# Another order of the work on every engine of a fused attention and FFN kernel, and a rotation whose sine half is multiplied in place

## Chip, core and metric

The kernel runs on one core of one Trainium2 chip. The metric is the device time of one execution in microseconds (us), as the median of the runs shown. A core has five engines that run side by side, each with its own list of instructions in a fixed order: PE (TensorE, the matrix products), DVE (VectorE), ACT (ScalarE), POOL (GpSimd) and SP (SyncE, which here only issues DMAs). They meet through semaphores: an instruction that waits for one stops everything behind it on its own engine.

## What is computed

The reference takes x of shape (4, 1024, 128). It first adds one full attention layer (width 128, keys over all 1024 tokens) behind a modulated layer norm, then a stack of six layers, and adds the result to x, scaled by a gate. Each layer of the stack is local attention followed by a gated FFN:

```python
for i in range(DEPTH):
    x = attn_layer(shift_tokens(x), Wqkv[i], q_scale[i], k_scale[i], Wo[i]) + x
    x = ffn_layer(shift_tokens(x), ln_g[i], ln_b[i], W1[i], b1[i], W2[i], b2[i]) + x
```

`attn_layer` projects to q, k and v (16 heads of width 64), normalises q and k to unit length and multiplies them by gains, rotates them (`q * cos * scale + rotate_half(q) * sin * scale`, and k with the inverse scale), and lets each window of 32 tokens attend to itself and the window before. `rotate_half` swaps the two halves of a head, the first with a minus sign. `ffn_layer` is a layer norm, a product to 2 x 341 columns, a times gelu(gate), and a product back to 128.

## The kernel before

The first stage, up to about 200 us, is the full attention layer; the change does not touch it. The rest is one software pipeline over 384 units. A unit is one tile of 128 tokens and 8 of the 16 heads, so a layer has 64 units (`UNITS`), two for each of its 32 tiles. An FFN block covers 512 tokens, hence 8 units (`UNROLL`), and there are 48 blocks.

Every engine runs a loop `for step in range(STEPS + 3 * UNROLL)` whose body is a list of calls written out by hand. A call such as `scores(step - 3)` issues the instructions of unit `step - 3`; the number is the lag of that stage. `block_at(step, 2)` gives the FFN block whose third step this is: it answers in one step of eight, and the second argument is called the place below. The order of the calls in the body is the order of the engine's instructions, and the only order that exists: steps of different engines are tied by semaphores alone.

What one unit goes through, with the line of the trace:

- PE: `projection(n, 0)` makes q in bank 0 of PSUM and `projection(n, 1)` makes k in bank 1, each three products of 128x512 (L853, as is `value_projection`, v in bank 5). fp32 values are split in a high and a low part, so three products stand for one.
- ACT: `square` (L609) of q and k. DVE: `rotation(n, 0)` and `rotation(n, 1)` (L1228 to L1230) multiply q and k by the cosine table into `rcos` and by the sine table into `rsin`; two instructions of 256 columns put the halves where `rotate_half` wants them. `square_sum` (L1201) and `guarded` (L1210) give the squared lengths, `inverse_norm` on ACT (L589, L592) the inverse lengths.
- POOL: `rotated` (L440) adds `rcos` and `rsin` into `qks`, and `normed` (L448) multiplies by the inverse length into `qkr`.
- PE: `turn_q` (L890) transposes q into bank 2, ACT's `q_turned` (L617) copies it out, `turn_k` (L898) and `k_turned` (L642, L643) do the same for k. `scores` (L878) makes 64 small products, in bank 3, onto a mask that ACT's `mask_seeded` (L652) has put there.
- DVE `row_maximum` (L1258) and `below_maximum` (L1266), ACT `exponential` (L661), DVE `probability_sum` and `inverse_sum`, POOL `probabilities` (L476): the softmax. PE `turn_probabilities` (L911) transposes it in bank 4, ACT `probabilities_turned` (L624) copies it to `probT`.
- PE `attend` (L937) makes 64 small products of `probT` with v in banks 6 and 7. v was copied to `vtok` by ACT's `values` (L632) and moved by 32 tokens into `vsh` by two DMAs of SP (`values_shifted`). ACT's `attended` (L582) copies the result to `aoT`.
- Every second unit PE's `output` (L953, 16 products in bank 5, the bank of v) multiplies by Wo, and DVE's `residual` (L1238) adds the input.

An FFN block adds on PE `ffn_tokens` (L965), `ffn_features` (L983), `ffn_gate_products` (L999), `ffn_values` (L1010) and `ffn_down` (L1022), in banks 4, 6 and 7, with their partners on the other engines: `ffn_statistics`, `ffn_normed`, `ffn_gated`, `ffn_out` on DVE, `ffn_inverse`, `ffn_affine`, `ffn_high`, `ffn_gates`, `gated_high` on ACT, `ffn_low` (L461) and `gated_low` (L469) on POOL. Bank 4 is shared by the transposed probabilities and four FFN stages, so these wait for `pts_ready`, which counts the copies to `probT`.

SP fetches the shifted input of four units at a time with `x_half` (L305, L306, tile `xsh`); ACT's `x_high` (L602) and POOL's `x_low` (L428) split it. At a layer's end SP also fetches the next layer's weights, six sections of 512 KB (`section_renewed`, L273), and the rotation tables, in the order of its own loop; ACT fetches the FFN's weights.

A wait is written so:

```python
def need(eng, what, value):
    if value > 0:
        eng.wait_ge(s[what], value)
```

## Time and profile before

| | |
|---|---|
| time, median of 3 runs | 3194.32 us (3193.43 to 3195.56) |
| the profiled execution's own time | 3188.01 us |
| its span, first to last instruction | 3186.2 us |
| mean granted TensorE clock | 0.994 of full speed |
| busy: PE | 3118.0 us, 98% |
| busy: PE weight loads (PEld) | 2601.3 us, 82% |
| busy: DVE | 2708.1 us, 85% |
| busy: ACT | 2524.1 us, 79% |
| busy: POOL | 2425.9 us, 76% |

Busy time is the union of an engine's instructions; on PE they overlap, and their ends are modelled, so starts say more than durations there. In a timeline a row is a run of like instructions: its start in us, how long it lasts to the end of the last one, the engine, the line, the operation, what it writes and reads, and their number. Behind it in brackets stands how long the engine sat idle before the row, and what released it. On the other engines consecutive instructions also overlap by some 0.1 us, so the distance of two starts is what one costs.

### The profile page before, as it was taken

Reading aid. Unit: us, or ns where it says so; the run is one execution under the profiler, and the core shown is the slowest. Engines: PE = TensorE matmul, PEld = TensorE weight load, DVE = VectorE, ACT = ScalarE, POOL = GpSimd, SP = SyncE. Lnnn points to the kernel's source line nnn. Section 1 sums busy time; section 2 is a strip of 40 time slices with the busy share of each in tenths; the row PEclk is TensorE's granted clock in tenths of the full one; section 3 lists DMA queues with packets and bytes.
Section 4 is the critical chain, followed back from the end, with each engine's and each line's share of the span. In section 5 each row is a group of like instructions: output and inputs, shape, how many; then the busy total and the mean of one; then the engine's idle time right before and its main releaser. Section 6 shows DMA issues by size and latency. Waiting matters only on the chain. (4 is left out here: it accounts for less than half of the span.)

```text
span 3186.2 us, 151118 instructions
## 1 busy us (share of the span) xinstructions
PE 3118.0 (98%) x63141; PEld 2601.3 (82%) x63141; DVE 2708.1 (85%) x6367; ACT 2524.1 (79%) x5242; POOL 2425.9 (76%) x1513
## 2 busy tenths in 40 slices
PE   8979999999999999999999999999999999999996
PEld 6768888888888888888888888888888888888885
DVE  6779888888888888888888888888888888888883
ACT  4458888878888888888888888888888888888884
POOL 4558877777877788777787877777878777887773
PEclk9999999999999999999999999999999999999998
DMA  4621111131111132111131111122111132121111
GB/s 165 215 92 47 47 51 43 51 100 54 44 46 51 42 104 58 43 46 50 46 100 54 51 44 43 51 89 66 49 46 44 43 91 70 43 58 46 50 53 29
DMA packets 109717, 200.09 MB, mean 63 GB/s; under 512 B 19184, under 2 KB 39920, under 8 KB 108272
## 3 DMA queue, kind: packets, MB, share of 16 engines
q1 hardware_dynamic: 107024, 185.17, 19.5%
q8 instruction: 503, 8.24, 1.1%
q10 hardware_dynamic: 2016, 5.25, 0.6%
q14 instruction: 174, 1.43, 0.2%
HBM read 41.45 MB, written 23.07 MB: 20 GB/s over the span
## 5 line engine op out<-in xcount | busy, mean ns | idle before, releaser
L440 POOL TENSOR_TENSOR qks<-work 128x1024 f32<-128x1024 f32 x384 | 910.8, 2372 | 488.5 <-DVE work L1230 469.8
L853 PE MATMUL psum<-wparts,xhi 128*128 128x512 f32 x2304 | 783.7, 421 | 11.9 <-POOL xlo L428 6.9
L448 POOL TENSOR_TENSOR qkr<-qks,rnorm 128x1024 f32<-128x1024 f32 x384 | 732.1, 1907 | 0.2
L1228 DVE TENSOR_TENSOR work<-psum,rot 128x512 f32<-128x512 f32 x768 | 522.4, 680 | 21.7 <-POOL qks L440 17.2
L609 ACT ACTIVATE sq<-psum 128x512 f32<-128x512 f32 x768 | 454.9, 592 | 104.4 <-PE psum L853 76.8
L1201 DVE TENSOR_REDUCE ssq<-sq 128x8 f32<-128x512 f32 x768 | 474.0, 653 | 0.0
L853 PE MATMUL psum<-wparts,xlo 128*128 128x512 f32 x1152 | 455.6, 395 | 0.0
L937 PEld LDWEIGHTS psum<-probT,vsh 64*64 64x64 f32 x12288 | 325.9, 134 | 139.9 <-issue 139.4
L853 PEld LDWEIGHTS psum<-wparts,xhi 128*128 128x128 f32 x2304 | 384.5, 191 | 62.4 <-DVE work L1230 7.5
L878 PE MATMUL psum<-kT,qTs 64*32 64x64 f32 x24576 | 421.7, 218 | 2.0 <-issue 2.0
L878 PEld LDWEIGHTS psum<-kT,qTs 64*32 64x32 f32 x24576 | 359.6, 107 | 67.7 <-issue 66.7
L476 POOL TENSOR_TENSOR probn<-prob,psumr 128x512 f32<-128x512 f32 x384 | 401.4, 1045 | 5.9 <-PE psum L911 5.9
L937 PE MATMUL psum<-probT,vsh 64*64 64x32 f32 x12288 | 391.3, 222 | 1.8 <-issue 1.8
L937 PE MATMUL psum<-probT,vtok 64*64 64x32 f32 x12288 | 383.2, 219 | 0.0
L953 PE MATMUL psum<-aoT,wo 128*128 128x128 f32 x3072 | 375.9, 276 | 0.7 <-ACT aoT L582 0.7
L953 PEld LDWEIGHTS psum<-aoT,wo 128*128 128x128 f32 x3072 | 359.5, 192 | 0.9 <-ACT aoT L582 0.8
L937 PEld LDWEIGHTS psum<-probT,vtok 64*64 64x64 f32 x12288 | 328.0, 135 | 0.0
L1229 DVE TENSOR_TENSOR work<-psum,rot 128x256 f32<-128x256 f32 x768 | 316.9, 413 | 0.0
L1230 DVE TENSOR_TENSOR work<-psum,rot 128x256 f32<-128x256 f32 x768 | 316.5, 412 | 0.0
L1258 DVE TENSOR_REDUCE nmax<-psum 128x8 f32<-128x512 f32 x384 | 262.8, 684 | 48.9 <-PE psum L878 48.7
L582 ACT ACTIVATE aoT<-psum 128x512 f32<-128x512 f32 x384 | 227.9, 593 | 91.0 <-PE psum L937 91.0
L652 ACT ACTIVATE psum<-mask 128x512 f32<-128x512 bf16 x384 | 230.5, 600 | 67.3 <-DVE sdiff L1266 64.5
(150 smaller groups left out, 6088.2 us busy)
## 6 DMA issues: line engine op xcount, KB each, us to landing
vsh<-vtok SPq DMA_DIRECT2D x384, 192.0 KB, 2.4
vsh<-vtok SPq DMA_DIRECT2D x384, 64.0 KB, 2.5
wsplit<-wstage SPq DMA_DIRECT2D x15, 1024.0 KB, 6.4
wparts<-wsplit SPq DMA_DIRECT2D x30, 512.0 KB, 3.8
xsh<-xs_in SPq DMA_DIRECT2D x192, 64.0 KB, 2.1
ff_x<-x_mid SPq DMA_DIRECT2D x96, 128.0 KB, 2.4
wraw<-Wqkv_dram SPq DMA_DIRECT2D x18, 512.0 KB, 4.2
rsplit<-rstage SPq DMA_DIRECT2D x5, 1024.0 KB, 3.8
```

What stands on the lines that cost most here:

```text
L440: pool.tensor_tensor(qks[:, :, :], rcos, rsin, ALU.add).then_inc(s["add_ready"], 1)
L448: pool.tensor_tensor(qkr[:, n % 2, :, :], qks[:, :, :], rnorm[:, :].unsqueeze(2).to_broadcast([P, 2 * OCT, DH]), ALU.mult).then_inc(s["qkr ...
L476: pool.tensor_tensor(probn[:, :, :], prob[:, n % 2, :, :], psumr[:, n % 2, 1, :].unsqueeze(2).to_broadcast([P, OCT, KEYS]), ALU.mult).then ...
L609: act.activation(sq[:, w * OCT:(w + 1) * OCT, :], bank[w].rearrange("p (h n) -> p h n", n=DH), ACT.Square).then_inc(s[("sqq_ready", "sqk_r ...
L853: mm = pe.matmul(out, xparts[xp][:, ti, :], wparts[:, SECTION_AT[w, oc], wp_, :], start=(k == 0), stop=(k == 2))
L878: mm = pe.matmul(bank[3][row:row + WIN, c:c + KEYS], qTs[r * 64:r * 64 + 64, n % 2, a, w * WIN:w * WIN + WIN], kT[r * 64:r * 64 + 64, oc * ...
L937: mm = pe.matmul(bank[6 + wh][r * 64:r * 64 + 64, a * 64 + w2 * WIN:a * 64 + w2 * WIN + WIN], vwin[w2][wh * 64:wh * 64 + 64, tp, oc, (2 * ...
L953: mm = pe.matmul(bank[5][:, 0:P], wo[:, k, :], aoT[:, tp, k, :], start=(k == 0), stop=(k == HEADS // 2 - 1))
L1201: dve.tensor_reduce(ssq[:, w * OCT:(w + 1) * OCT, 0], sq[:, w * OCT:(w + 1) * OCT, :], AX.X, ALU.add).then_inc(s[("ssq_ready", "ssk_ready" ...
L1228: dve.tensor_tensor(rc, x3, table(0, 0, DH), ALU.mult)
L1229: dve.tensor_tensor(rs[:, :, 0:H], x3[:, :, H:DH], table(1, 0, H), ALU.mult)
L1230: dve.tensor_tensor(rs[:, :, H:DH], x3[:, :, 0:H], table(1, H, H), ALU.mult).then_inc(s[("rotq_ready", "rotk_ready")[w]], 1)
```

## The change

Nothing is computed that was not computed before, and no buffer or bank is added. Three things change: the order of the calls in the loops of PE, DVE, ACT and POOL; some lags (v one step later on PE, `exponential` on ACT, `normed` and `rotated` on POOL, `guarded` and `row_maximum` on DVE by one, the FFN's features and gates and their partners by one place), with the waits and the two DMAs for v's weights that follow from them; and the rotation. There DVE multiplies q and k by the sine table in place, in one instruction of 512 columns, and POOL's add swaps the halves, in two instructions of half the size. The signs in the sine table and the gains move accordingly.

```diff
@@ @@ SP's loop
-                section_renewed(renewed_at(step, 2), SECTION_AT[2, 0])
-                section_renewed(renewed_at(step, 3), SECTION_AT[2, 1])
+                section_renewed(renewed_at(step, 3), SECTION_AT[2, 0])
+                section_renewed(renewed_at(step, 4), SECTION_AT[2, 1])
...
@@ @@ POOL
-                pool.tensor_tensor(qks[:, :, :], rcos, rsin, ALU.add).then_inc(s["add_ready"], 1)
+                H = DH // 2
+                pool.tensor_tensor(qks[:, :, 0:H], rcos[:, :, 0:H], rsin[:, :, H:DH], ALU.add)
+                pool.tensor_tensor(qks[:, :, H:DH], rcos[:, :, H:DH], rsin[:, :, 0:H], ALU.add).then_inc(s["add_ready"], 1)
...
                 ffn_weights_low(entered_at(step, 16))
-                gated_low(block_at(step, 5))
+                normed(step - 5)
+                gated_low(block_at(step, 6))
+                rotated(step - 4)
+                x_low(step - 2)
                 ffn_low(block_at(step, 4))
                 probabilities(step - 8)
-                x_low(step - 2)
-                normed(step - 4)
-                rotated(step - 3)
...
@@ @@ ACT
+                exponential(step - 5)
+                x_high(step)
+                ffn_gates(block_at(step, 3))
                 values(step - 5)
+                ffn_affine(block_at(step, 2))
+                square(step - 1, 0)
+                ffn_high(block_at(step, 2))
+                probabilities_turned(step - 7)
+                q_turned(step - 3)
+                inverse_norm(step - 2)
+                square(step - 1, 1)
+                mask_seeded(step - 3)
                 gated_high(block_at(step, 3))
-                probabilities_turned(step - 7)
-                ffn_high(block_at(step, 2))
-                square(step - 1, 0)
-                inverse_norm(step - 2)
-                q_turned(step - 3)
                 ffn_inverse(block_at(step, 1))
-                x_high(step)
-                mask_seeded(step - 3)
-                square(step - 1, 1)
                 attended(step - 7)
                 k_turned(step - 3)
-                ffn_gates(block_at(step, 2))
-                ffn_affine(block_at(step, 1))
-                exponential(step - 4)
...
@@ @@ PE
-                need(pe, "pts_ready", min(step - 5, STEPS))
+                need(pe, "pts_ready", min(step - 6, STEPS))
...
+                value_projection(step - 4)
+                ffn_gate_products(block_at(step, 2), step)
                 projection(step, 0)
+                ffn_features(block_at(step, 1), step)
+                scores(step - 3)
                 ffn_values(block_at(step, 2))
                 turn_probabilities(step - 6, (block_at(step, 1), "f_xnT", lambda b: b + 1), (block_at(step, 2), "f_u", lambda b: b * CH + 1),
                                    (block_at(step, 4), "f_out", lambda b: b + 1), (last_block_at(step, 5), "yo_ready", lambda k: k + 1))
-                scores(step - 3)
+                turn_q(step - 2)
+                projection(step, 1)
                 ffn_tokens(block_at(step, 0), step)
-                turn_q(step - 2)
                 output(step - 7)
-                projection(step, 1)
+                ffn_down(block_at(step, 3), step)
                 attend(step - 6, block_at(step, 2))
                 turn_k(step - 2)
-                ffn_features(block_at(step, 0), step)
                 turned_back(last_block_at(step, 4), step)
-                ffn_down(block_at(step, 3), step)
-                ffn_gate_products(block_at(step, 1), step)
-                value_projection(step - 3)
...
@@ @@ DVE
-                dve.tensor_tensor(rs[:, :, 0:H], x3[:, :, H:DH], table(1, 0, H), ALU.mult)
-                dve.tensor_tensor(rs[:, :, H:DH], x3[:, :, 0:H], table(1, H, H), ALU.mult).then_inc(s[("rotq_ready", "rotk_ready")[w]], 1)
+                dve.tensor_tensor(rs, x3, table(1, 0, DH), ALU.mult).then_inc(s[("rotq_ready", "rotk_ready")[w]], 1)
...
+                probability_sum(step - 6)
+                ffn_gated(block_at(step, 4))
+                row_maximum(step - 5)
+                guarded(step - 3)
+                added(last_block_at(step, 6))
+                inverse_sum(step - 6)
+                below_maximum(step - 5)
                 ffn_statistics(block_at(step, 2))
-                below_maximum(step - 5)
+                rotation(step - 2, 0)
                 residual(step - 9)
-                ffn_normed(block_at(step, 2))
-                rotation(step - 2, 0)
-                probability_sum(step - 6)
-                added(last_block_at(step, 6))
                 ffn_out(block_at(step, 5))
                 scaled(last_block_at(step, 5))
+                ffn_normed(block_at(step, 2))
                 rotation(step - 2, 1)
-                inverse_sum(step - 6)
                 square_sum(step - 2, 0)
-                ffn_gated(block_at(step, 3))
                 square_sum(step - 2, 1)
-                guarded(step - 2)
-                row_maximum(step - 4)
```

The wait on `pts_ready` moves from `step - 5` to `step - 6` in `ffn_features` and `ffn_gate_products`, which now stand ahead of the step's own transposed probabilities; in `ffn_gate_products` the wait on `aot_ready` moves in the same way.

How the rows stand on PE, the engine with the most work, in a step at place 0 of an FFN block, from v's product to the first product with V. Line 853 is a projection (855 after the change), `probn` the turn of the probabilities, `kT,qTs` the scores, `ff_x` the FFN's tokens, `qkr` the turn of q, `aoT,wo` the output product. A row that stands for 32 products is one of 64 in the trace. Before:

```order
L853 MATMUL psum<-wparts,xhi 128x512 x2
L853 MATMUL psum<-wparts,xlo 128x512
L853 MATMUL psum<-wparts,xhi 128x512 x2
L853 MATMUL psum<-wparts,xlo 128x512
L911 MATMUL psum<-ident,probn 128x128 x4
L878 MATMUL psum<-kT,qTs 32x64 x32
L965 MATMUL psum<-ident,ff_x 128x128 x4
L890 MATMUL psum<-ident,qkr 128x128 x4
L953 MATMUL psum<-aoT,wo 128x128 x8
L853 MATMUL psum<-wparts,xhi 128x512 x2
L853 MATMUL psum<-wparts,xlo 128x512
L937 MATMUL psum<-probT,vsh 64x32 x4
```

And now:

```order
L855 MATMUL psum<-wparts,xhi 128x512 x2
L855 MATMUL psum<-wparts,xlo 128x512
L855 MATMUL psum<-wparts,xhi 128x512 x2
L855 MATMUL psum<-wparts,xlo 128x512
L880 MATMUL psum<-kT,qTs 32x64 x32
L913 MATMUL psum<-ident,probn 128x128 x4
L892 MATMUL psum<-ident,qkr 128x128 x4
L855 MATMUL psum<-wparts,xhi 128x512 x2
L855 MATMUL psum<-wparts,xlo 128x512
L967 MATMUL psum<-ident,ff_x 128x128 x4
L955 MATMUL psum<-aoT,wo 128x128 x8
L939 MATMUL psum<-probT,vsh 64x32 x4
```

The scores have moved ahead of the turn of the probabilities, directly behind q's products, and the k products (the last pair of L855) stand ahead of the tokens and the output product, which now comes last before the products with V. So the turn of the probabilities, which used to have the scores, the turn of q, often the output and k behind it before the products with V need its copy, now has the turn of q and k behind it in a step without output.

The other place is ACT, which copies what PE makes, in a step in which it also splits the input (`xhi<-xsh`), with the semaphores each instruction waits for. Before, from the copy of the turned k on:

```order
L643 ACTIVATE kT<-psum 128x4x128 [waits trk_ready]
L661 ACTIVATE prob<-sdiff 128x512 [waits pn_ready,sub_ready]
L632 ACTIVATE vtok<-psum 128x512 [waits vsh_in1,vp_ready]
L624 ACTIVATE probT<-psum 128x512 [waits pv_ready,pt_ready]
L609 ACTIVATE sq<-psum 128x512 [waits ssq_ready,projq_ready]
L589 ACTIVATE lnss<-ssg 128x16 [waits sg_ready]
L592 ACTIVATE rnorm<-lnss 128x16 [waits qkr_ready,ln_ready]
L617 ACTIVATE qTs<-psum 128x512 [waits sim_ready,trq_ready]
L602 ACTIVATE xhi<-xsh 128x256 [waits vp_ready,xsh_in0]
L652 ACTIVATE psum<-mask 128x512 [waits sub_ready]
L609 ACTIVATE sq<-psum 128x512 [waits ssk_ready,projk_ready]
```

And now, from the same copy on:

```order
L645 ACTIVATE kT<-psum 128x4x128 [waits trk_ready]
L663 ACTIVATE prob<-sdiff 128x512 [waits pn_ready,sub_ready]
L604 ACTIVATE xhi<-xsh 128x256 [waits vp_ready,xsh_in0]
L634 ACTIVATE vtok<-psum 128x512 [waits vsh_in1,vp_ready]
L611 ACTIVATE sq<-psum 128x512 [waits ssq_ready,projq_ready]
L626 ACTIVATE probT<-psum 128x512 [waits pv_ready,pt_ready]
L619 ACTIVATE qTs<-psum 128x512 [waits sim_ready,trq_ready]
L591 ACTIVATE lnss<-ssg 128x16 [waits sg_ready]
L594 ACTIVATE rnorm<-lnss 128x16 [waits qkr_ready,ln_ready]
L611 ACTIVATE sq<-psum 128x512 [waits ssk_ready,projk_ready]
```

The split of the input, which waits for a DMA, stood behind the copy of the turned q; it now stands near the front, ahead of the copy of v, the square of q, the copy `probT` and all the rest of the step.

## Rows read from the trace of the kernel before

**Rows 1.** Page, part 1: busy time of each engine, share of the span, instructions
```profile
PE 3118.0 (98%) x63141; PEld 2601.3 (82%) x63141; DVE 2708.1 (85%) x6367; ACT 2524.1 (79%) x5242; POOL 2425.9 (76%) x1513
```

**Rows 2.** Stretch, us, busy: PE, PEld, DVE, ACT, POOL; PEclk, DMA share, GB/s
```profile
300.00:3100.00 2800.00, 2793.81 (x59019) 2332.52 (x59018) 2446.26 (x5681) 2322.26 (x4852) 2218.45 (x1378) 1.00 0.20 56
3100.00:3186.00 86.00, 61.53 (x1080) 49.06 (x1078) 35.78 (x88) 41.91 (x77) 30.23 (x22) 0.85 0.13 35
```

**Rows 3.** Timeline of PE, a plain step: start, us, line, operation, count
```profile
1512.55 0.71 PE L853 MATMUL psum<-wparts,xhi 128*128 128x512 f32 x2
...
1513.79 0.40 PE L853 MATMUL psum<-wparts,xlo 128*128 128x512 f32 x1
1514.03 0.60 PE L911 MATMUL psum<-ident,probn 128*128 128x128 f32 x4
1514.56 1.10 PE L878 MATMUL psum<-kT,qTs 64*32 64x64 f32 x64
1515.59 0.65 PE L890 MATMUL psum<-ident,qkr 128*128 128x128 f32 x4
1516.00 0.71 PE L853 MATMUL psum<-wparts,xhi 128*128 128x512 f32 x2
1516.55 0.39 PE L853 MATMUL psum<-wparts,xlo 128*128 128x512 f32 x1
1516.87 0.32 PE L937 MATMUL psum<-probT,vsh 64*64 64x32 f32 x8
...
1518.35 0.71 PE L853 MATMUL psum<-wparts,xhi 128*128 128x512 f32 x2
```

**Rows 4.** Timeline of PE, transposes of q behind those of the tokens
```profile
1521.88 0.60 PE L890 MATMUL psum<-ident,qkr 128*128 128x128 f32 x4
1522.32 0.94 PE L953 MATMUL psum<-aoT,wo 128*128 128x128 f32 x7
```

**Rows 5.** Timelines of PE and of POOL before the gate products
```profile
1532.25 0.66 PE L898 MATMUL psum<-ident,qkr 128*128 128x128 f32 x4
1532.83 0.71 PE L999 MATMUL psum<-ff_hi,wff 128*128 128x512 f32 x2
...
1531.45 1.28 POOL L461 TENSOR_TENSOR ff_lo<-ff_n,ff_hi 128x512 fp32r<-128x512 f32 x1
```

**Rows 6.** Timelines of PE, SP's queue, ACT and PE at layer boundaries
```profile
2122.44 0.39 PE L853 MATMUL psum<-wparts,xlo 128*128 128x512 f32 x1
...
2119.98 3.21 SPq L273 DMA_DIRECT2D wparts<-wsplit  x2
...
2123.84 0.60 SPq L306 DMA_DIRECT2D xsh<-xs_in  x1
...
2129.52 0.42 ACT L602 ACTIVATE xhi<-xsh 128x256 fp32r<-128x256 f32 x1 [0.95 <-DMA xsh<-xs_in]
...
2166.61 0.72 PE L853 MATMUL psum<-wparts,xhi 128*128 128x512 f32 x2 [0.98 <-POOL xlo L428]
```

**Rows 7.** Timeline of ACT in the plain step above
```profile
1514.67 0.60 ACT L624 ACTIVATE probT<-psum 128x512 f32<-128x512 f32 x1 [0.24 <-PE psum L911]
1515.16 0.59 ACT L609 ACTIVATE sq<-psum 128x512 f32<-128x512 f32 x1
```

**Rows 8.** Timelines of ACT and of PE: who waits for the copy probT
```profile
3113.88 0.62 ACT L624 ACTIVATE probT<-psum 128x512 f32<-128x512 f32 x1
...
3114.64 0.63 PE L965 MATMUL psum<-ident,ff_x 128*128 128x128 f32 x4 [0.15 <-ACT probT L624]
```

**Rows 9.** Groups of DVE and POOL by form: busy us, mean ns, idle before
```profile
L1228 DVE TENSOR_TENSOR work<-psum,rot 128x512 f32<-128x512 f32 x768 | 522.4, 680 | 21.7 <-POOL qks L440 17.2 <-ACT sq L609 4.3
...
L1229 DVE TENSOR_TENSOR work<-psum,rot 128x256 f32<-128x256 f32 x768 | 316.9, 413 | 0.0
...
L440 POOL TENSOR_TENSOR qks<-work 128x1024 f32<-128x1024 f32 x384 | 910.8, 2372 | 488.5 <-DVE work L1230 469.8 <-POOL qkr L448 18.7
```

**Rows 10.** Timeline of PE in the tail: a turn that waits for FFN output
```profile
3143.01 0.63 PE L911 MATMUL psum<-ident,probn 128*128 128x128 f32 x4 [0.93 <-DVE xs_in L1309]
```

More of the change, by code:

```diff
@@ L991, in ffn_gate_products @@
                 pe.wait_ge(s["f_xl"], b + 1)
-                need(pe, "pts_ready", min(step - 5, STEPS))
+                need(pe, "pts_ready", min(step - 6, STEPS))
                 for ch in range(CH):
@@ L996, in ffn_gate_products @@
                         need(pe, "f_u", b * CH)
-                        need(pe, "aot_ready", min(step - 5, STEPS))
+                        need(pe, "aot_ready", min(step - 6, STEPS))
                     for k, (xp, wp_) in enumerate(PARTS):
@@ L1364, in rotary_tables @@
         tab[:, 0, n, :] = np.concatenate([cos * m, cos * m], -1)
[L1365 removed]
+        tab[:, 1, n, :] = np.concatenate([sin * m, -sin * m], -1)
     return np.ascontiguousarray(tab.reshape(TPB, P, 2, 2, DH).transpose(1, 0, 2, 3, 4))
@@ L1382 @@
     gain = _np.stack([a["q_scale"], a["k_scale"]], 1)
-    swapped = _np.concatenate([gain[..., DH // 2:], gain[..., :DH // 2]], -1)
     data = {
@@ L1393 @@
         "b1_cols": b1.reshape(2, CH, P, DEPTH).transpose(2, 3, 0, 1),
-        "gains": _np.stack([gain, swapped], 1).reshape(1, -1),
+        "gains": _np.stack([gain, gain], 1).reshape(1, -1),
         "c_t": inputs["L0_c"].T,
```

2 lines of the change are left out of this document (removed).

## Prediction

> **What bounds the kernel now.** I read the page's busy times first. PE is busy for 98% of the span, the next engine, DVE, for 85% [rows 1]. Ends on PE are modelled, so this alone proves little; I read the stretches next. From 300 to 3100 us PE shows 6.2 us without work in 2800, at full clock throughout, and only in the last 86 us does it stand idle for 24.5 us [rows 2]. Then PE's timeline: in a plain step (no output product, no FFN) PE goes from one product to the next at a distance that its size sets, 0.24 us for 512 columns, and comes round after 5.80 us [rows 3]. So PE is the bound, with its own instructions and not with waits. The change removes no instruction from PE. What it can win is what PE waits for, plus what it loses where two kinds of product meet.
>
> How much is that? Most of it is hidden in two places. The gate products start 0.58 us after the turned k, where a turn between small and large products takes 0.41 (1515.59 to 1516.00 in the plain step): they wait 0.17 us. POOL's `ff_lo`, their input, ends at 1532.73 and they start 0.10 later [rows 3, 5]. That is there in each of the 48 blocks: 8.2 us. The rest is in the 6.2 us of visible idleness, of which one kind comes again at layer boundaries: the input split waits for its DMA, ACT with it, and PE for the split, 0.98 us at 2166.61 [rows 6]. Together some 14 us, 0.45% of the time. More a new order can't win in the loop.
>
> **The change, part by part.** Sum against the profiled execution, 3188.0 us. It lies 6.3 us below the median of the runs, 3194.3; I add that at the end.
>
> *The gates.* Counted from the q product of the features' step, the gate products stood behind q, the turn of the probabilities, the scores, the turn of q, k, V's products and the turn of k: 0.70 + 0.53 + 1.03 + 0.41 + 0.87 + 1.48 = 5.0 us [rows 3]. Now the features (0.44) and v (0.78) lie between as well: 6.2. `ff_lo` stays on POOL behind the same add, which waits for DVE's rotation of the preceding unit, at about the same distance from q as before; it should be 1 us early: -8.2 us. Bounds: -8.2 and 0.
>
> *Waits at the layer boundaries and for qkr.* Of the visible 6.2 us I take 4 as gone, since the output, the tokens and the `qkr` turn stand later or have more slack; one stall of 2 us that nothing explains stays: -4. Bounds: -6 and 0.
>
> *Meetings of large and small products.* The products with V start 0.32 us after k's last, 0.08 more than the usual 0.24 [rows 3]. The scores start 0.53 us after four transposes begin, where such a group behind another costs 0.44: 0.09 more [rows 3, 4]. The scores now follow q, a large product (0.08 for 0.09, 384 times, -4 us), and in every second step V's products follow the output, a small one like a transpose (0.09 for 0.08, 192 times, +2 us): -2 us; bounds -4 and +4, as these are hundredths. The Trainium skill has a rule on this, in TensorEngine Tiling (Array Packing), Key Properties: changing the tiling mode drains the engine. By that rule a switch would wait for the end of what runs, 0.40 us after the start of a large product, so 0.16 more in place of 0.08; the sum would be 384 times 0.08, +31 us, if transposes cost no more than now. The trace shows that large product and switch already, at k, with its 0.08, and the row decides.
>
> *The sine in place.* DVE drops two instructions of 0.41 us for one of 0.68, twice per unit. They overlap by some 0.1, so it gains about 0.1 us per unit, and loses nothing [rows 9]. It is not the bound: 0. POOL gets two halves for one add of 2.37 us. The nearest row of 512 columns, `ff_lo`, takes 1.28 us, so two take 2.56, +0.19 per unit at most, and 0 at least [rows 5, 9]. POOL was busy 2218 of 2800 us [rows 2]; some 0.19 x 366 = 70 us more make it 82%. What hides it: `qkr` is not read before the next step but one. If that cover were gone, it would cost up to 0.19 per unit, 73 us. I take 0.
>
> *The copy `probT`.* Here the new order is tighter. In a plain step the turn of the probabilities used to start 2.84 us before the products with V (1514.03 to 1516.87). Now between them lie the turns themselves (0.49), the turn of q (0.36 before a large product) and k (0.87): 1.72 us. ACT starts its copy 0.64 us after the turn starts, and needs 0.60 [rows 3, 7]; PE follows 0.14 after such a copy's end, as where the tokens waited for it (3114.50 to 3114.64) [rows 8]. That is 1.38 us: PE does not wait, with 0.34 us to spare, provided that ACT is free. It should be, since the instruction ahead is now the square of q, whose product ended before the scores, over 1 us earlier: 0. In steps with output or down products there is 1.7 us more. In the step of the features, bank 4 has to be read by `ffn_affine` while the scores run, which just fits, and at layer starts the FFN weights' split stands ahead of `probT`: +1 together (0 to +3).
>
> *The input split at the layer boundary.* This is where the change adds a wait. `x_high` needs the DMA into `xsh`; behind it on ACT are now the copy of v, the square of q, and `probT`, for which PE waits. At a boundary SP issues two weight sections first, the second when the last k product of the old weights is done. The trace has k's last product at 2122.44, `xsh` issued at 2123.84, landed as ACT starts at 2129.52, 7.1 us after k [rows 6]. In the new order (v first) that k product starts 4.0 us into its step, by the distances of rows 3; the DMA lands at 11.1. The step is 7.6 us long, and ACT arrives at `x_high` some 1.4 us into the next, at 9.0. From 11.1 it needs 0.42, 0.48, 0.48, 0.60 and the 0.14 until PE goes on at 13.2, and V's products would have been due 4.3 us into the plain step, at 11.9: PE waits 1.3 us, at five boundaries: +6.5. Bounds: 0 (ACT had to wait only 0.95 us in a later place, and a quicker landing hides it all) and +16.5 (3.3 us each, if the DMA lands, as in the trace, 9.5 us after the first section, which SP now issues 3.7 us into the step, close to the second). The second `xsh` after a boundary falls into the step of the down products, which cover it.
>
> *Start and end.* In the last 86 us units wait for FFN stages in bank 4, 0.93 us once [rows 10], and the last FFN block is one chain that keeps its length. I take -1; bounds -4 and +3.
>
> Sum: -8.2 - 4 - 2 + 0 + 0 + 1 + 6.5 - 1 = -7.7, say -8: 3180 for the profiled execution, **3186 us** for the median.
>
> **The rivals.**
>
> *ACT late at `probT` (slower).* Place: the three plain steps of each block, 144 in all. What decides is whether ACT is free within 0.34 us of the turn's end. If it is one instruction late, about 0.5 us (the distance 1514.67 to 1515.16 [rows 7]), PE waits 0.15 to 0.2 us, and the lateness feeds the next step, since ACT has some ten copies in 5.8 us; at 0.2 us x 144 = +29 the median is 3215. For it: ACT's calls are packed more closely around the turns than before. Against it: ACT was idle for 0.24 us ahead of this copy, behind its earlier neighbours. Chance 0.13.
>
> *The boundaries give it all back (same).* With 3.3 us at each of five, +16.5 in place of +6.5, the sum is +2 and the median 3196; with 2.6 it is about -1.5 and 3193. The late `x_high` is then seen, and the gates' gain too. Chance 0.2.
>
> *Everything goes (faster by more).* The DMA lands in time, and the tail shortens by 4: -8.2 - 6 - 4 + 1 = -17, median 3177. Chance 0.17.
>
> *PE has room (faster by far).* The mechanism would be that weight loads overlap better in the new order, and the products' distance itself shrinks: at 0.01 us per large product, nine per unit, 35 us, median 3159. The Trainium skill, Perfetto Trace Analysis, Identifying the Most-Contended Engine, says that a busy PE is a poor measure and that the share of weight loads should be taken; here that is 82%, not 98% [rows 1], which would leave room. Against it stands the steady distance of rows 3. Chance 0.03.
>
> *The change doesn't do what it says (same).* The gates may find another input late, `f_u` or the mask, for 0.1 to 0.2 us per block, and keep their 8 us: 3194. Chance 0.08.
>
> **How the numbers follow.** What is left, 0.39, is the forecast, 3186, and with it 0.17 and 0.03 are faster by over 0.2% (6.4 us, about what a measurement of this kernel can tell from none). The forecast's own range, 3180 to 3192, reaches over that bound (3187.9) for about a tenth of its weight: faster 0.39 x 0.9 + 0.2 = 0.55. Same: 0.04 + 0.2 + 0.08 less 0.04 for boundaries that cost yet more, 0.28. Slower: 0.13 + 0.04 = 0.17. The range of 8 in 10 leaves out the late ACT (0.13) and the room on PE (0.03): 3174 to 3201, where the low end is all the gains with some unseen ones, and the high end boundaries and `ffn_affine` at their upper bounds with no gain in the tail.
>
> **What would show it.** Right: PE's gate products start 0.41 us or less after what stands ahead of them would end, with no wait for `ff_lo`; the plain step still takes 5.80 us; ACT's idle time for `xsh` at boundaries stays or grows, and V's products show a wait there; DVE's busy time falls by some 100 us, POOL's rises by up to 73. Wrong: a plain step of 5.9 us or more, with ACT's `probT` not idle before its start; PE's idle time from 300 to 3100 well above 10 us; or 0.23 us in place of 0.24 for a large product.

## The result, and the profile after

The changed kernel takes 3241.55 us (median of 4 runs, 3240.07 to 3242.66), the kernel before 3193.88 in the runs beside it (4 runs, 3186.4 to 3195.56). The ratio is 1.0161, 95% interval 1.0149 to 1.0173: **slower by 1.6%**, some 50 us (the two medians alone give 47.7 us, 1.5%), where 3186 was forecast and 3201 was the upper end of the range.

The page's busy times, as in [rows 1]:

```profile
PE 3133.0 (97%) x63141; PEld 2634.2 (81%) x63141; DVE 2621.6 (81%) x5599; ACT 2447.0 (76%) x5242; POOL 2494.7 (77%) x1897
```

DVE is down by 86.5 us and POOL up by 68.8, near the forecast sizes, though for DVE only about half of it comes from the rotation (see below). PE shows 15 us more busy time for the same instructions. The two stretches, with the columns of [rows 2]:

```profile
300.00:3100.00 2800.00, 2761.19 (x58040) 2324.34 (x58032) 2322.52 (x4865) 2208.79 (x4769) 2246.10 (x1714) 0.99 0.19 55
3100.00:3238.00 138.00, 112.08 (x2133) 92.19 (x2127) 77.96 (x171) 82.00 (x164) 70.35 (x54) 0.92 0.13 36
```

From 300 to 3100 us PE now stands without work for 38.8 us, where it was 6.2, and the mean clock is 0.99. Idle time well above 10 us there was one of the forecast's own signs of being wrong. Who made it wait, from the list of waits over the same stretch (line that waited, what released it: us in total, times, longest):

```profile
PE psum L892 <- POOL qkr L450: 16.0, 5, 3.2
PE psum L855 <- DVE x_mid L1238: 14.7, 5, 2.9
PE psum L939 <- issue: 5.9, 4, 2.0
PE psum L1024 <- ACT probT L626: 1.4, 5, 0.4
```

The first two lines are nearly all of it, and neither was in the forecast. Five waits for `qkr` lie where a layer's FFN weights are split; they end at 773, 1265, 1762, 2258 and 2751 us. A sixth of the same length, for the first layer, ends at 281 us, ahead of this list. Five for `x_mid` lie in the last layer, one in each block from 2813 us on; a sixth ends at 3146 us, behind the end of this list. Take POOL, ACT and PE at the first place (timelines, columns as in [rows 3]):

```profile
762.76 1.05 POOL L478 TENSOR_TENSOR probn<-prob,psumr 128x512 f32<-128x512 f32 x1
768.71 2.44 POOL L457 TENSOR_TENSOR wff<-wff_raw,wff 128x1066 fp32r<-128x1066 f32 x1 [4.90 <-ACT wff L719]
771.11 1.90 POOL L450 TENSOR_TENSOR qkr<-qks,rnorm 128x1024 f32<-128x1024 f32 x1
```

```profile
767.53 1.09 ACT L719 ACTIVATE wff<-wff_raw 128x1066 fp32r<-128x1066 f32 x1
```

```profile
769.21 0.66 PE L913 MATMUL psum<-ident,probn 128*128 128x128 f32 x4
773.06 0.66 PE L892 MATMUL psum<-ident,qkr 128*128 128x128 f32 x4 [3.20 <-POOL qkr L450]
...
774.36 0.32 PE L939 MATMUL psum<-probT,vsh 64*64 64x32 f32 x8
774.49 0.32 PE L939 MATMUL psum<-probT,vtok 64*64 64x32 f32 x8
...
774.80 0.44 PE L939 MATMUL psum<-probT,vtok 64*64 64x32 f32 x8
775.02 0.44 PE L939 MATMUL psum<-probT,vsh 64*64 64x32 f32 x8
```

POOL has ended its products with the reciprocal at 763.8 and goes on to the low part of the weights (L457). That needs ACT's high part (L719), which ACT makes only at the start of its step 14, so POOL stands idle for 4.9 us. Behind L457 stands `normed` (`qkr`), and PE's turn of q waits for it, 3.20 us. Then something else shows: the small products with V, whose groups of eight are 0.13 us apart at the start (774.36 to 774.49), come 0.22 apart from 774.80 on. The stretches around it, PEclk being the column behind the counts:

```profile
760.00:770.00 10.00, 9.86 (x236) 8.21 (x234) 7.72 (x16) 7.44 (x17) 4.93 (x5) 1.00 0.10 30
773.50:778.00 4.50, 4.50 (x76) 3.82 (x75) 2.21 (x4) 3.31 (x9) 4.50 (x4) 0.63 0.00 0
778.00:788.00 10.00, 10.00 (x237) 8.52 (x237) 8.35 (x17) 6.88 (x15) 8.76 (x8) 1.00 0.27 70
```

The granted clock was full before the wait, and its mean is 0.63 in the 4.5 us behind it: for 3.4 of these it is at the lower of its two levels, 1.2 of 2.4 GHz. The same wait does not always do this. Behind the first layer's the clock stays full:

```profile
281.23 0.66 PE L892 MATMUL psum<-ident,qkr 128*128 128x128 f32 x4 [3.20 <-POOL qkr L450]
```

```profile
281.00:295.00 14.00, 13.40 (x312) 11.05 (x313) 10.26 (x20) 10.11 (x23) 13.17 (x11) 1.00 0.20 50
```

The other place is DVE and PE in the last layer:

```profile
2810.42 0.69 DVE L1325 TENSOR_TENSOR yout<-psum,xtok 128x512 f32<-128x512 f32 x1 [3.25 <-PE psum L976]
...
2811.69 0.68 DVE L1229 TENSOR_TENSOR work<-psum,rot 128x512 f32<-128x512 f32 x1
...
2812.89 0.28 DVE L1238 TENSOR_TENSOR x_mid<-psum,xs_in 128x128 f32<-128x128 f32 x1
```

```profile
2809.78 0.60 PE L976 MATMUL psum<-ident,yT 128*128 128x128 f32 x4
2813.31 1.19 PE L855 MATMUL psum<-wparts,xhi 128*128 128x512 f32 x2 [2.94 <-DVE x_mid L1238]
```

`added` (L1325, the output's last sum) waits 3.25 us for the turned-back output, which PE makes at 2809.78. Behind it stand the rotation of q and the residual (L1238, `x_mid`), and PE's v, next in its list, waits for that: 2.94 us. Again two products of 512 columns then take 1.0 us instead of 0.55 (2813.31 to 2814.30 in the trace). In the kernel before, `added` stood behind the residual.

A third wait is the one that was forecast. ACT waits for the input's DMA at a layer boundary, copies `probT` at 1648.58 only, and PE waits for it (its releaser is not shown, "issue"):

```profile
1647.31 0.42 ACT L604 ACTIVATE xhi<-xsh 128x256 fp32r<-128x256 f32 x1 [3.00 <-DMA xsh<-xs_in]
```

```profile
1649.28 0.32 PE L939 MATMUL psum<-probT,vsh 64*64 64x32 f32 x8 [1.98 <-issue]
```

### The profile page after: what moved, and what is told of

The parts are those of the page before. It is cut to its first block, busy times and chain, and to the rows that moved or that the text cites. A ratio compares the mean times of both kernels' runs of the same rounds, so it can differ in the third digit from the quotient of the medians.

```text
span 3238.2 us, 150734 instructions
## 1 busy us (share of the span) xinstructions
PE 3133.0 (97%) x63141; PEld 2634.2 (81%) x63141; DVE 2621.6 (81%) x5599; ACT 2447.0 (76%) x5242; POOL 2494.7 (77%) x1897
## 4 chain that ended last, share of the span: by engine, by line
PE 85%; POOL 2%; issue 2%; ACT 1%; DVE 1%; DMA 1%; SPq 0%; POOLq 0%; DVEq 0%; ACTq 0%
PE psum L855 24%; PE psum L939 12%; PE psum L880 12%; PE psum L955 10%; PE psum L900 7%; PE psum L913 6%; PE psum L892 5%; PE psum L1001 3%; PE psum L1012 3%; PE psum L1024 3%; DMA xsh<-xs_in 1%; POOL qkr L450 1%; PE psum L967 1%; PE psum L985 1%; POOL wff L457 0%
## 5 line engine op out<-in xcount | busy, mean ns | idle before, releaser
L855 PE MATMUL psum<-wparts,xhi 128*128 128x512 f32 x2304 | 800.8, 429 | 28.1 <-DVE x_mid L1238 17.6
L441 POOL TENSOR_TENSOR qks<-work 128x512 f32<-128x512 f32 x384 | 492.4, 1282 | 313.0 <-DVE work L1230 280.8
L1229 DVE TENSOR_TENSOR work<-psum,rot 128x512 f32<-128x512 f32 x768 | 521.4, 679 | 101.5 <-POOL qks L442 93.4
L1230 DVE TENSOR_TENSOR work<-psum,rot 128x512 f32<-128x512 f32 x768 | 521.5, 679 | 0.0
L442 POOL TENSOR_TENSOR qks<-work 128x512 f32<-128x512 f32 x384 | 491.3, 1279 | 0.0
L1203 DVE TENSOR_REDUCE ssq<-sq 128x8 f32<-128x512 f32 x768 | 486.4, 674 | 0.0
L855 PE MATMUL psum<-wparts,xlo 128*128 128x512 f32 x1152 | 460.3, 400 | 0.0
L855 PEld LDWEIGHTS psum<-wparts,xhi 128*128 128x128 f32 x2304 | 382.5, 193 | 70.7 <-issue 18.8
L626 ACT ACTIVATE probT<-psum 128x512 f32<-128x512 f32 x384 | 230.0, 599 | 221.8 <-PE psum L913 221.4
L955 PEld LDWEIGHTS psum<-aoT,wo 128*128 128x128 f32 x3072 | 370.0, 192 | 13.7 <-ACT aoT L584 1.2
```

Of the source, the lines that this page charges most:

```text
L441: pool.tensor_tensor(qks[:, :, 0:H], rcos[:, :, 0:H], rsin[:, :, H:DH], ALU.add)
L442: pool.tensor_tensor(qks[:, :, H:DH], rcos[:, :, H:DH], rsin[:, :, 0:H], ALU.add).then_inc(s["add_ready"], 1)
L855: mm = pe.matmul(out, xparts[xp][:, ti, :], wparts[:, SECTION_AT[w, oc], wp_, :], start=(k == 0), stop=(k == 2))
L955: mm = pe.matmul(bank[5][:, 0:P], wo[:, k, :], aoT[:, tp, k, :], start=(k == 0), stop=(k == HEADS // 2 - 1))
L1203: dve.tensor_reduce(ssq[:, w * OCT:(w + 1) * OCT, 0], sq[:, w * OCT:(w + 1) * OCT, :], AX.X, ALU.add).then_inc(s[("ssq_ready", "ssk_ready" ...
L1229: dve.tensor_tensor(rc, x3, table(0, 0, DH), ALU.mult)
```

## Experiments

Theory A: two calls stand too early for their inputs, `ffn_weights_low` on POOL and `added` on DVE; each wait is passed on to PE, and a stretch at the lower clock follows it. Theory B: the engines are simply too full in the new order, or the waits move elsewhere. Theory C: the lower clock comes from the new mix of products, not from the waits.

**The weights' low part one step later** (`e1_weights`, on the changed kernel)

```diff
-                ffn_weights_low(entered_at(step, 16))
+                ffn_weights_low(entered_at(step, 17))
```

> The changed kernel, with POOL's low part of the FFN weights one step later (place 17 in place of 16). Theory A (two calls stand too early in the new order, each wait of 3 us is followed by a stretch at the low clock): POOL's idle time before this split (29.5 us over six layers) goes, with it PE's waits for qkr at the turn of q (3.2 us at five places) and the low clock right behind them. 4.4 to 5.9 us per layer start, five or six of them: 3241.5 - 28 = 3214 (3210 to 3219). Theory B (POOL is simply too full in the new order, since the add is now two instructions): the wait comes back one step later with the same size, 3238 to 3243. Theory C (the low clock comes from the new mix of products and not from waits): PE's waits go, the stretches at half clock at 775, 1266, 1761, 2259 and 2751 us stay, 3225 (only 16 us of waits gone).

Measured 3209.02 us (3202.76 to 3211.04), ratio to the kernel before 1.0057 (1.0040 to 1.0074), so 33 us of the 51 are gone, by the difference of the ratios. A had said 3210 to 3219, 1 us above this; the first layer's wait, which was in that range only at its lower end, is among what is gone. The runs scatter by some 8 us here; the two profiled executions, 3238.2 and 3209.2, are 29 us apart. The list of waits has no `qkr` left, and no stretch at the lower clock is left at any of the five places: C falls here, B too.

```profile
PE psum L855 <- DVE x_mid L1238: 14.7, 5, 2.9
```

**`added` behind the residual** (`e2_added`, on the changed kernel)

```diff
-                added(last_block_at(step, 6))
                 inverse_sum(step - 6)
...
                 residual(step - 9)
+                added(last_block_at(step, 6))
```

> The changed kernel, with DVE's last addition (yout) behind the residual in place of ahead of the softmax's reciprocal. Theory A: in the last layer's blocks 41 to 46 PE no longer waits for x_mid behind the turned-back output, and the low clock behind these waits goes: 5.6 + 4.5 + 5.7 + 4.5 + 5.8 + 4.1 = 30 us, 3241.5 - 30 = 3211 (3208 to 3216). Theory B (the wait for the turned-back output is only moved): the rotation of k behind it is late by 1 us, and PE's turns wait instead; half of it stays, about 3226. Theory C (clock from the mix of products): the 2.9 us waits go, 15 to 17 us, low clock stays, 3225.

Measured 3213.27 us, ratio 1.0072 (1.0057 to 1.0087): 28 us gone, within A's 3208 to 3216. The wait for `x_mid` has gone from the list, and the lower clock with it from the last layer's blocks. Behind the unchanged waits for `qkr` the clock was lower for longer here, up to 10.2 us at a time, and also behind the first layer's.

```profile
PE psum L892 <- POOL qkr L450: 16.0, 5, 3.2
```

**Both** (`e3_both`)

> Both edits together. Theory A: they are independent, 28 + 30: 3241.5 - 58 = 3184 (3180 to 3190), below the 3193.9 of the kernel before, and no half clock from 300 to 3100 us but for the one at 2147 us behind the input split. Theory B: 3225 to 3240. Theory C: 3210.

Measured 3176.25 us (3174.96 to 3179.86), ratio 0.9956 (0.9939 to 0.9972): under the kernel before by 13 us, and further down than 3180. Both effects together are 65 us (1.0161 - 0.9956 = 0.0205), the two alone 33 + 28 = 61; within the intervals they add up, and from 300 to 3100 us no stretch at the lower clock is left. What is left is the forecast wait at the boundaries, now first in the list:

```profile
PE psum L939 <- issue: 5.9, 5, 1.6
PE psum L1024 <- ACT probT L626: 1.3, 3, 0.7
```

**Both, and the input's split put back** (`e4_both_split`)

```diff
@@ @@ ACT
-                x_high(step)
                 ffn_gates(block_at(step, 3))
...
                 inverse_norm(step - 2)
+                x_high(step)
                 square(step - 1, 1)
@@ @@ POOL
-                x_low(step - 2)
                 ffn_low(block_at(step, 4))
                 probabilities(step - 8)
+                x_low(step - 2)
```

> Both edits, and the split of the input back to where it stood in the kernel before: on ACT behind the inverse lengths and ahead of k's square, on POOL last. Theory A: the wait for xsh no longer stands ahead of v's copy and probT; the excess of 1.2, 2.05, 1.7, 1.2 us (and 2.5 with the low clock at 2147) before the products with V goes, and up to 1 us for the low part comes back at four places: 4 to 8 us under the run with both edits, about 3178 (3174 to 3183). Rival: the split is late for POOL, the low part waits there, and v's or q's product at the layer's start takes the loss back: within 2 us of the run with both edits.

Measured 3168.62 us (3166.96 to 3171.58), ratio 0.9934 (0.9919 to 0.9949), 7.6 us under `e3_both`: within the 4 to 8 expected of the step, though the time itself is under the expected 3174 to 3183, as that of `e3_both` was under its range. From 300 to 3100 us PE stands without work for 1.9 us in all. This is the best version: 21 us under the kernel before, 0.66%.

```profile
PE psum L880 <- issue: 1.6, 2, 1.0
```

```profile
300.00:3100.00 2800.00, 2798.06 (x59404) 2359.01 (x59404) 2375.86 (x4980) 2255.07 (x4878) 2296.24 (x1753) 1.00 0.20 56
```

**Only ACT's part put back** (`e9_split_act_only`: the edit above without POOL's half)

> As e4, but only ACT's split of the input is put back (ahead of k's square); POOL's low part of it stays where the change put it, ahead of ff_lo and of the products with the reciprocal. Theory A (ACT's wait for xsh ahead of probT is the cost): the time of e4, 3168.6 (3166 to 3172). Rival (POOL then stands in wait for ACT's part at the layer boundaries, with probabilities and qkr behind it): part of the gain is lost, 3172 to 3178, and PE shows waits for qkr or pT at boundaries.

Measured 3171.10 us (3170.03 to 3173.64), ratio 0.9940 (0.9926 to 0.9955), not to be told from `e4_both_split`. No wait for `qkr` shows on PE. So ACT's wait ahead of `probT` was the cost, and POOL's place does not matter within what these runs can tell.

**The weights' wait mended from the other side** (`e8_act_split_13`: `added` as in `e2_added`, POOL as changed)

```diff
-                ffn_weights_high(entered_at(step, 14))
+                ffn_weights_high(entered_at(step, 13))
```

> The changed kernel with DVE's last addition behind the residual, as in e2 and e3; here the FFN weights' wait is mended from the other side: ACT makes the high part one step earlier (13 in place of 14), POOL's low part stays where the change put it. Theory A (what costs is that POOL arrives before ACT's part is made): POOL finds it ready, and the time is that of e3, 3176 (3172 to 3182). Rival (POOL's 2.4 us at this point are what delays qkr, ready or not): PE still waits some 1 us at the turn of q at five layer starts, or ACT's own instruction of 1.1 us delays probT there: 3185 or more. Second rival: ACT waits for the last down product of the layer or the DMA of the weights, and all of ACT stands: 3200 or more.

Measured 3178.88 us (3175.57 to 3182.82), ratio 0.9962 (0.9948 to 0.9976): that of `e3_both`. POOL's 2.44 us ahead of `qkr` cost nothing when its input is there. What cost was the meeting of the two engines, not POOL's load.

**In reverse: the kernel before with `added` first in its step** (`e7_before_added_early`)

> The kernel before, with only DVE's last addition (yout) moved ahead of all else in its step. Theory A (waits behind a call that stands too early): it waits for the turned-back output until 2847.5 us in the time of the trace of before, sdiff and x_mid follow, x_mid ends at 2849.1 in place of 2845.1, and PE's v, due at 2847.2, waits 1.9 us in six blocks; with what a low clock behind such waits adds, 12 to 30 us slower, ratio 1.004 to 1.009. Theory B (the loss needs the rest of the new order, which has less slack): under 6 us slower, ratio under 1.002.

Measured 3210.20 us, ratio 1.0059 (1.0044 to 1.0074), some 19 us slower, inside A's 12 to 30 and far from B. PE's waits for `x_mid`, in the six blocks, come to 1.67 us each, those for the rotation behind it (L1230) to 0.2:

```profile
PE psum L853 <- DVE x_mid L1238: 10.0, 6, 1.7
```

This run shows more. The waits are alike, but the blocks are not: measured from the tokens' product of one block to the next, they take 3.97, 2.57, 3.97, 3.89, 2.59 and 3.94 us longer than in the kernel before. The stretches of 10 us behind the six waits, in the same order:

```profile
2786.00:2796.00 10.00, 8.45 (x153) 6.60 (x154) 9.14 (x21) 7.25 (x17) 5.22 (x3) 0.83 0.10 29
2851.00:2861.00 10.00, 8.11 (x160) 6.16 (x159) 9.80 (x22) 7.70 (x18) 5.19 (x3) 1.00 0.10 29
2916.00:2926.00 10.00, 9.09 (x155) 7.09 (x156) 9.13 (x21) 8.00 (x18) 5.22 (x3) 0.83 0.11 30
2981.00:2991.00 10.00, 8.68 (x154) 6.77 (x155) 9.23 (x21) 7.57 (x18) 5.22 (x3) 0.83 0.09 28
3046.00:3056.00 10.00, 8.37 (x169) 6.31 (x173) 9.88 (x23) 8.02 (x19) 5.24 (x3) 1.00 0.10 29
3110.00:3120.00 10.00, 8.40 (x152) 6.58 (x153) 9.13 (x21) 7.26 (x17) 5.22 (x3) 0.83 0.10 28
```

Where the mean is 0.83 the clock was at the lower level for 3.4 us, four times; twice, with 1.00, it did not fall. The loss is 3.94 us on average with such a stretch and 2.58 without: one of them costs **1.36 us**. The same wait of PE, at the same place of the program, was followed by it or not. (Of the 2.58, the start of v is late by 1.93, and q behind it, which waits for the rotation, adds some 0.5.) The changed kernel gives a second reading: measured in the same way, its blocks in the last layer take 67.1 us where the clock was lower for 6.8 us and 65.9 where it was for 3.4, so the second stretch cost 1.2.

**ff_lo later, by one instruction and by a step** (`e10_lo_one_later`, `e11_lo_next_step`, on `e4_both_split`)

```diff
@@ @@ e10, POOL
-                ffn_low(block_at(step, 4))
                 probabilities(step - 8)
+                ffn_low(block_at(step, 4))
@@ @@ e11, POOL
                 normed(step - 5)
+                ffn_low(block_at(step, 5))
...
-                ffn_low(block_at(step, 4))
```

> As e4, with POOL's ff_lo behind the products with the reciprocal, 1.05 us later in each block. It tests the prediction's term for the gates: there ff_lo ends 1.26 us before the gate products start, so nothing may change: 3168.6 (3165 to 3173). Rival (other inputs and the margin of the semaphore make the slack smaller than 1.05 us): 0.1 to 0.3 us in each of 48 blocks, 3174 to 3184.

> As e4, with POOL's ff_lo behind the next step's qkr, some 4.1 us later in each block, so that it ends 2.9 us after the gate products are due. It measures what a regular wait costs beyond itself. Waits alone: 48 x 2.9 = 139 us, 3308. Theory A (a wait of this size is mostly followed by a stretch at the low clock, which costs 1.3 us for each 3.4 us of it, as the blocks of the run with the early addition show): 62 to 125 us on top, 3370 to 3430, and the mean granted clock falls to 0.95 or so. Theory B (the clock follows rare waits only, or the neighbouring work takes the wait up): under 3320, clock above 0.985.

The first takes 3169.34 us (ratio 0.9930, 0.9913 to 0.9946), no change: the gates do have over 1 us of slack now. The second takes 3250.89 us, ratio 1.0190 (1.0174 to 1.0205), 82 us more than `e4_both_split`, 1.7 per block, where I had expected 2.9. That was my slip: ff_lo moves behind two instructions of 1.0 and 1.9 us, and of these 2.9 us the slack of 1.26 covers a part; with the 0.10 us from ff_lo's end to the gates' start that makes 1.74 per block, 84 us in 48 blocks. But what A wanted on top, the clock, did not come at all:

```profile
PE psum L1001 <- issue: 69.1, 45, 1.8
```

```profile
300.00:3100.00 2800.00, 2728.94 (x57698) 2288.27 (x57694) 2305.71 (x4828) 2203.28 (x4738) 2230.15 (x1702) 1.00 0.19 55
```

45 waits of some 1.5 us, and not one stretch at the lower clock in 2800 us. So the claim that a wait is mostly followed by a slow stretch is wrong for waits of this size, and what the expectation called theory B was right on the clock. What holds in these traces: of the twelve waits of 2.9 to 3.2 us in the changed kernel eleven brought a fall, which began between 0.9 us before their end and 1.7 behind it, and the one at 281 us was not (in `e2_added` the wait at that place was). Of the waits of 1.67 above it was four in six, of these 45 none. And of the 28 other waits of 1.1 to 2.1 us that PE shows from 300 to 3100 us in the traces of all versions, two: the one of 1.61 at 2145.4 in the changed kernel and one of 2.11 at 2622.7 in `e6_before_sine`, but not 1.98 at 1649.3 in the changed kernel or 2.02 in the kernel before. What decides stays open.

**The sine in place, alone and undone** (`e6_before_sine`: the kernel before with the new rotation; `e5_old_rotation`: `e4_both_split` with the old one, table and gains included)

```diff
@@ @@ DVE (e6; e5 the other way)
-                dve.tensor_tensor(rs[:, :, 0:H], x3[:, :, H:DH], table(1, 0, H), ALU.mult)
-                dve.tensor_tensor(rs[:, :, H:DH], x3[:, :, 0:H], table(1, H, H), ALU.mult).then_inc(s[("rotq_ready", "rotk_ready")[w]], 1)
+                dve.tensor_tensor(rs, x3, table(1, 0, DH), ALU.mult).then_inc(s[("rotq_ready", "rotk_ready")[w]], 1)
@@ @@ POOL
-                pool.tensor_tensor(qks[:, :, :], rcos, rsin, ALU.add).then_inc(s["add_ready"], 1)
+                pool.tensor_tensor(qks[:, :, 0:H], rcos[:, :, 0:H], rsin[:, :, H:DH], ALU.add)
+                pool.tensor_tensor(qks[:, :, H:DH], rcos[:, :, H:DH], rsin[:, :, 0:H], ALU.add).then_inc(s["add_ready"], 1)
```

> The kernel before, with the sine in place alone. Theory A: nothing, within 0.1% of the kernel before; DVE's busy time falls from 2708 to some 2620, POOL's rises from 2426 to some 2495. Rival: in the order of before the gate products wait 0.17 us for ff_lo, which stands behind this addition on POOL; if the two halves make it 0.19 us later, each of 48 blocks loses that: +9 us, ratio 1.003.

> The version with both calls later and the split of the input put back (3168.6 us), with the rotation of the kernel before: three products per operand on DVE, one addition of 1024 columns on POOL. Theory A (the sine in place is worth nothing either way, since PE is the bound and both engines are covered): same within 3 us, 3166 to 3172, DVE's busy time up by some 90 us, POOL's down by some 70. Rival (POOL's two halves eat slack that PE feels): 5 us or more faster with one addition. Second rival (DVE's saved instruction is what lets the new order run): 5 us or more slower.

The kernel before with the sine in place takes 3188.85 us, ratio 0.9992 (0.9983 to 1.0002). The best version without it takes 3170.03 (3169.51 to 3172.72), ratio 0.9937 (0.9924 to 0.9949), 1.4 us from 3168.62. In both orders it is worth nothing that can be told from noise in the time, as forecast. In the traces an undisturbed block takes 60.77 us with and without it in the new order, and 60.91 in place of 60.99 with it in the old one. The sizes behind it were off. The page of `e5_old_rotation`:

```profile
PE 3110.3 (98%) x63141; PEld 2616.8 (83%) x63141; DVE 2667.4 (84%) x6367; ACT 2443.2 (77%) x5242; POOL 2440.3 (77%) x1513
```

Against `e4_both_split` (DVE 2618.8, POOL 2493.2) DVE has 48.6 us more, not 90, and POOL 52.9 less, not 70. `e6_before_sine` says the same: DVE 2661.6 us, 46.5 less than the kernel before, not some 90, and POOL 2479.3, 53.4 more. The other 40 us by which DVE's busy time is below that of the kernel before, and 15 of POOL's 69, went with the order; no run splits them further.

## Why the prediction was wrong

**What bounds the kernel: right.** PE stays the bound, and every loss shows as its wait or as its clock.

**The gates, -8.2 (bounds -8.2 and 0): right in kind, larger in size.** In the changed kernel:

```profile
1539.67 1.26 POOL L463 TENSOR_TENSOR ff_lo<-ff_n,ff_hi 128x512 fp32r<-128x512 f32 x1
```

```profile
1541.02 0.66 PE L900 MATMUL psum<-ident,qkr 128*128 128x128 f32 x4
1541.43 0.71 PE L855 MATMUL psum<-wparts,xhi 128*128 128x512 f32 x2
...
1542.21 0.63 PE L1001 MATMUL psum<-ff_hi,wff 128*128 128x512 f32 x2
...
1544.32 0.63 PE L855 MATMUL psum<-wparts,xhi 128*128 128x512 f32 x2
```

ff_lo ends at 1540.93, 1.28 us before the gates start, where 1 us was forecast. They start 0.78 us after a large pair, and the next product follows 2.10 us behind. Before, the gates started 0.62 us after the turned k, the next product 2.26 behind them, and v's own distance was 0.69 (medians of the five blocks from 850 to 1130 us), in place of the 0.41 and 0.78 of a plain step: 2.38 us for the gates. After it is 2.10 + 0.79 + 0.78, less 0.78 and 0.79 of a plain step: 2.10. So the gates gained 0.28 us, 13 us in 48 blocks. I had counted the wait ahead of them (0.17) and not the rest, which lies inside the group.

**Waits at the layer boundaries and for qkr, -4 (bounds -6 and 0): right.** In the best version 1.9 of the 6.2 us are left.

**Meetings of large and small products, -2 (bounds -4 and +4): +3.** An undisturbed block took 60.99 us before (median) and takes 60.77: -0.22, so all but the gates cost +0.06 to 0.07 per block, 3 us in all. The plain step, five groups and their distances:

```profile
1507.96 0.71 PE L855 MATMUL psum<-wparts,xhi 128*128 128x512 f32 x2
...
1508.74 0.63 PE L855 MATMUL psum<-wparts,xhi 128*128 128x512 f32 x2
...
1509.54 1.10 PE L880 MATMUL psum<-kT,qTs 64*32 64x64 f32 x64
1510.57 0.66 PE L913 MATMUL psum<-ident,probn 128*128 128x128 f32 x4
1511.06 0.60 PE L892 MATMUL psum<-ident,qkr 128*128 128x128 f32 x4
1511.41 0.72 PE L855 MATMUL psum<-wparts,xhi 128*128 128x512 f32 x2
...
1513.77 0.71 PE L855 MATMUL psum<-wparts,xhi 128*128 128x512 f32 x2
```

From v to v it is 5.81 us, before 5.80 [rows 3]: the meeting at the scores moved, and none was saved. The rule of the Trainium skill (TensorEngine Tiling (Array Packing), Key Properties), by which a switch of mode waits for the engine to drain, would have made this +31 by the prediction's estimate; the trace does not agree: scores behind q's products start 0.33 us after the last of them (1509.21 to 1509.54 in the trace), 0.09 over the usual 0.24 and ahead of that product's modelled end, 0.40 after its start.

**`probT`, 0, and +1 for what stands around it (0 to +3): right in the loop.** ACT stood idle ahead of 310 of the 384 copies until PE's turn was there, 221.4 us in all; PE waited for the copy 1.4 us in five places (L1024, in the list above). ACT late at `probT`, the rival on the slower side, did not happen. What this term had wrong at the layer starts is step 1 below.

**The input split at the boundary, +6.5 (bounds 0 and +16.5): right.** I said 1.3 us at five boundaries. Four show 1.13, 1.98, 1.61 and 1.14 us, 5.9 in all, and the fifth none; one was followed by the lower clock; taking them out gave 7.6 us (`e4_both_split` against `e3_both`).

**The sine in place, 0: right**, shown twice. Its "some 100 us" for DVE's busy time did not follow from its own 0.1 us per unit, which is 38 us; 46 to 49 were measured.

**Start and end, -1 (bounds -4 and +3): -1.** In `e3_both` the last two blocks' tokens are 2.6 us closer together than before, and the second block's tokens come 1.2 us later. In the changed kernel they came 3.4 us later; the wait of 3.20 us for the first layer's weights lies ahead of them.

Together: a block is 0.22 us shorter (0.14 in the last layer), some -10 in all; PE's idle time from 300 to 3100 us is 9.1 in `e3_both` against 6.2, +3; start and end -1: -8, and the profiled execution of `e3_both` is 8.2 us shorter than that of the kernel before (3178.0 and 3186.2). That is the forecast's -8; the medians are 13 us apart, and which of the two is nearer the mark these runs do not tell. So what the forecast priced came as priced, once two calls stand elsewhere. It failed in two steps that I did not take:

1. *"... at layer starts the FFN weights' split stands ahead of `probT`: +1 together."* I priced this call on ACT, where it runs, and not on POOL, where its partner waits for it. In the diff POOL's `ffn_weights_low` seems untouched, still first in its step. But what POOL's step ends with had changed, from the addition to the products with the reciprocal, so POOL came to it some 6 us earlier relative to ACT: in the kernel before it started 1.2 us after ACT's part was done, now it stands there 4.9 us before. Cost: 33 us by the medians of `e1_weights`, not 1.
2. *`added` has no term at all.* The diff moves it from behind the residual to ahead of it, while PE's turned-back output stayed last in its step. It runs in one layer of six, and I left it out as small. Cost: 28 us, for eight instructions.

A third omission adds two thirds to the others: a price for what follows a wait. I priced waits at their length. In the changed kernel the clock is at the lower level for sixteen times 3.4 us between 300 and 3100 us, in eleven falls, and never in the kernel before; at 1.36 us each, an estimate, 22 us. With the 38.8 us without work, less the 6.2 of before, that is 54, near the 52 by which the profiled span grew.

The chance of slower, 0.17, rested for 0.13 on a mechanism for which ACT had to be late in 144 plain steps, and for 0.04 on the boundaries. The real ones sat in rare steps. Their price is low only if a rare wait is short, and these were 3 us. One sum of the prediction leaves a term out: "everything goes" has no -2 for the meetings; with it the median there is 3175, not 3177.

## What to carry to other kernels

When an order is rewritten, check every call that waits for another engine, also those whose line in the diff did not move: what decides is when its engine arrives there relative to the maker of its input, and what stands behind it. Rare calls (once per layer, once per output block) deserve this most, since the steady step does not show them; here a dozen of them turned a gain of 0.4% into a loss of 1.6%. Put a call that waits for the last product of a step behind everything that the next step's first product needs, and for a wait of TensorE of some 3 us count one to three slow stretches of 3.4 us, by these runs 1.4 to 4 us, on top.

## What the runs showed of the hardware

In the changed kernel the clock fell behind eleven of twelve waits of some 3 us. In the traces of all versions it fell behind six of 34 waits of 1.1 to 2.1 us at rare places, four of these at one place, and behind none of 45 waits of 1.5 us, one per block. A stretch of 3.4 us at the lower level cost 1.36 us. The work in it does not take twice as long: in `e7_before_added_early` the turn of the probabilities took 0.99 us there in place of 0.53 and the scores 1.82 in place of 1.03.

The scaling of the output, `yT` on DVE, one instruction of 512 columns, took 487 ns in the kernel before and 1768 ns in the changed one (medians of eight). In its timeline POOL works on `qkr` at the same time, where POOL was idle before:

```profile
2801.74 1.76 DVE L1318 TENSOR_SCALAR yT<-xs_in,mod_col 128x512 f32<-128x512 f32 x1
```

```profile
2801.32 1.90 POOL L450 TENSOR_TENSOR qkr<-qks,rnorm 128x1024 f32<-128x1024 f32 x1
```

`yT` starts 0.42 us after POOL's instruction and ends at 2803.50, 0.28 us after it (2803.22). The Trainium skill, SBUF — State Buffer, section on SBUF's two separate sides, says that DVE and GpSimd share a pair of ports, which one of them holds for its whole instruction when DVE runs in a mode that needs both. The trace agrees in kind, and holds its own comparison: of the eight `yT` of the changed kernel six overlap with POOL's `qkr` and take 1762 to 1771 ns, and the last two, at 3195.6 and 3233.7 us, have no POOL work beside them and take 486. That `yT` ends only 0.28 us after POOL, less than the 0.49 it takes alone, is more than the rule says, and stays open. In `e4_both_split` the same instruction takes as long (1757 ns), and PE has 1.9 us without work in 2800: it costs nothing visible.
